# Four of sixteen groups fetched by one-hot matmuls from a table of pixel blocks in SBUF

## What was changed

In the tiles that have no scan beside them (the last 16 of the first three images, all 32 of the last) groups 12 to 15 are no longer gathered. `finish_work` also writes, for these four groups, a table of 256 blocks of 4x4 pixels, each with a border to 5x5 spots of 16 channels. Ahead of the first such tile the table is loaded into SBUF and split into three bf16 parts whose sum is the f32 value. For each point TensorE computes the distance of its block to all 256 blocks (a product of features), ScalarE turns that into a one-hot column, TensorE multiplies the one-hot by the three parts of both halves of the table (6 products of 400 columns per point), and VectorE multiplies the 25 spots by their bilinear weights and sums over three points at a time. To make room, `finish_work` loses its double buffers; the first image's finish is now a phase of the same code (`finish_phase`) in place of `project_phase` and `table_phase`.

```diff
+DENSE_GROUPS = (4, 4, 4, 4)
+FIRST_DENSE = (TILES // 2, TILES // 2, TILES // 2, 0)
...
 def gpsimd(pool):
...
-        gather(0, False)
-        with pool.Fori(1, TILES // 2) as i:
-            gather(i, True)
+        if first:
+            gather(0, 0, POINTS)
+            with pool.Fori(1, first // 2) as i:
+                gather(i, POINTS, POINTS)
+            gather(first // 2, POINTS, sparse)
+        else:
+            gather(0, 0, sparse)
+        with pool.Fori(first // 2 + 1, TILES // 2) as i:
+            gather(i, sparse, sparse)
...
 def tensor(pe):
...
+        def sample_blocks(n):
+            d = n - first
+            pe.wait_ge(rows_ready, d * TRIPLE + TRIPLE)
+
+            def distance(k, c):
+                pe.wait_ge(hot_ready, place(d, k) * BLOCK_CHUNKS + c + 1)
+                nc.tensor.matmul(ps_rows, dense.apart[:, k // TRIPLE, c, :], dense.rows[:, k % TRIPLE],
+                                 start=True, stop=True).then_inc(dist_ready, 1)
+
+            def fetch(k, i):
+                u = k * TRIPLE + i
+                pe.wait_ge(multiplied, place(d, k) * TRIPLE + i + 1)
+                for c in range(BLOCK_CHUNKS):
+                    for part in range(3):
+                        last = nc.tensor.matmul(dense.ps[u % 2][:, 0:SPOTS * GC], dense.hot[:, k % 2, c, i * P:(i + 1) * P],
+                                                dense.parts[:, c, k // TRIPLE, part, :], start=c == 0 and part == 0,
+                                                stop=c == BLOCK_CHUNKS - 1 and part == 2)
+                last.then_inc(dense_ready, 1)
+
+            distance(0, 0)
+            distance(0, 1)
+            for k in range(triples):
+                more = k + 1 < triples
+                pe.wait_ge(hot_ready, place(d, k + 1) * BLOCK_CHUNKS + 1)
+                if more:
+                    distance(k + 1, 0)
+                fetch(k, 0)
+                if more:
+                    distance(k + 1, 1)
+                fetch(k, 1)
+                fetch(k, 2)
...
 def scalar(act):
...
+        def sample_blocks(n):
+            d = n - first
+            for k in range(triples):
+                for c in range(BLOCK_CHUNKS):
+                    act.wait_ge(dist_ready, place(d, k) * BLOCK_CHUNKS + c + 1)
+                    nc.scalar.activation(dense.hot[:, k % 2, c, :], ps_rows, ACT.Relu, bias=dense.nearest[:, c:c + 1],
+                                         scale=-1.0).then_inc(hot_ready, 1)
...
 def vector(dve):
...
+        def sample_blocks(n):
+            d = n - first
+            for k in range(triples):
+                dve.wait_ge(reduced, place(d, k) + 1)
+                for i in range(TRIPLE):
+                    u = k * TRIPLE + i
+                    dve.wait_ge(dense_ready, place(d, k) * TRIPLE + i + 1)
+                    nc.vector.tensor_tensor(dense.product(k % 2)[:, i].rearrange("p (e c) -> p e c", c=GC),
+                                            dense.ps[u % 2][:, 0:SPOTS * GC].rearrange("p (e c) -> p e c", c=GC),
+                                            dense.weight[:, u, :].unsqueeze(2).broadcast_to((P, SPOTS, GC)),
+                                            ALU.mult).then_inc(multiplied, 1)
+                dve.wait_ge(multiplied, place(d, k + 1) * TRIPLE + 2)
+                nc.vector.tensor_reduce(dense.partial[:, k, :],
+                                        dense.product(k % 2).rearrange("p t (e c) -> p c (t e)", c=GC), AX.X,
+                                        ALU.add).then_inc(reduced, 1)
...
-        def unit(r, c, last_round):
+        def unit(r, c, last_round, dense_now, dense_next):
             n = r * ROUND + c + 1
             if not (last_round and c == ROUND - 1):
                 prepare(n + 1, 1 - c % 2, r * (ROUND // 2) + (c + 1) // 2 + 1)
-            combine(n, c % 2, r * (ROUND // 2) + c // 2 + 1)
+            if dense_now:
+                sample_blocks(n)
+            combine(n, c % 2, r * (ROUND // 2) + c // 2 + 1, sparse if dense_now else POINTS,
+                    n - first if dense_now else None)
+            if dense_next:
+                features(n + 1)
...
     scan_phase(nc, "first", (xn, ym, scan_w, 0))
-    project_phase(nc, "project", 0, x, ym, x1, padded1, conv, w)
-    table_phase(nc, "table1", 1, padded1, table1[0], w, True)
+    finish_phase(nc, "finish", finish(0))
```

More of the change, by code:

```diff
@@ L928, in table_phase @@
-def table_phase(nc, name, images, padded_in, table, w, project):
+def table_phase(nc, name, images, padded_in, table, w):
     with ExitStack() as ctx:
@@ L1099, with __init__, allocate, staging @@
 OFFSETS = 3 * POINTS
+BLOCK = 4
+BLOCKS_WIDE = W // BLOCK
+SIDE = BLOCK + 1
+SPOTS = SIDE * SIDE
+BLOCK_CHUNKS = BLOCKS_WIDE * BLOCKS_WIDE // P
+FEATURES = 16
+TRIPLE = 3
+ROUND_ONE = 1.5 * 2 ** 23
+ROUND_EIGHT = 1.5 * 2 ** 26
 ROUND = SCANS
 ROUNDS = TILES // ROUND
-def sample_work(nc, s, conv_in, x1, table, x2, w, image):
+DENSE_GROUPS = (4, 4, 4, 4)
+FIRST_DENSE = (TILES // 2, TILES // 2, TILES // 2, 0)
+class Dense:
+    def __init__(self, groups, first, blocks, w):
+        self.groups, self.first, self.blocks = groups, first, blocks
+        self.apart_words, self.block_words = groups * BLOCK_CHUNKS * P, SPOTS * groups * GC
+    def allocate(self, s):
+        n = self.groups * TAPS
+        self.near_spots = s.sb("near_spots", [P, SIDE])[:, :]
+        self.nearest = s.sb("nearest", [P, BLOCK_CHUNKS])[:, :]
+        self.apart = s.sb("block_measure", [P, self.groups, BLOCK_CHUNKS, P], BF16)
+        self.parts = s.sb("parts", [P, BLOCK_CHUNKS, self.groups, 3, SPOTS * GC], BF16)
+        at = TRIPLE * SPOTS * GC
+        self.weight = self.spare[:, 0, at:at + n * SPOTS].rearrange("p (n e) -> p n e", e=SPOTS)
+        small = self.spare[:, 1, at:]
+        self.block, self.local, self.square = (
+            small[:, j * 2 * n:(j + 1) * 2 * n].rearrange("p (a n) -> p a n", a=2) for j in range(3))
+        small = small[:, 6 * n:]
+        self.near = small[:, 0:2 * n * SIDE].rearrange("p (n e) -> p n e", e=SIDE)
+        self.hat_y = small[:, 2 * n * SIDE:3 * n * SIDE].rearrange("p (n e) -> p n e", e=SIDE)
+        small = small[:, 3 * n * SIDE:]
+        self.partial = small[:, 0:self.groups * TRIPLE * GC].rearrange("p (k c) -> p k c", c=GC)
+        self.feature = s.sb("feature", [P, TAPS, P])
+        self.rows = s.sb("rows", [P, TAPS // TRIPLE, TRIPLE * P], BF16)
+        self.hot = s.sb("hot", [P, 2, BLOCK_CHUNKS, TRIPLE * P], BF16)
+        self.ps = [s.ps(f"ps_dense{j}", [P, BANK]) for j in range(2)]
+    def staging(self, words):
+        return self.spare[:, 0, 0:words]
+    def staged_view(self):
+        return self.staging(self.block_words).rearrange("p (e g c) -> p g e c", g=self.groups, c=GC)
+    def part_view(self, c, part):
+        return self.parts[:, c, :, part, :].rearrange("p g (e c) -> p g e c", c=GC)
+    def product(self, j):
+        return self.spare[:, j, 0:TRIPLE * SPOTS * GC].rearrange("p (t m) -> p t m", t=TRIPLE)
@@ L1107, in sample_work @@
+def sample_work(nc, s, conv_in, x1, table, x2, w, image, dense):
     table = table.rearrange("q (g m) -> (q g) m", g=GROUPS)
@@ L1148, in sample_work, with place @@
     gathered = [s.sem(f"gathered{j}") for j in range(2)]
+    names = ("begun", "consts_loaded", "staged", "high_split", "rest_split", "middle_split", "split_done", "feature_ready",
+             "near_ready", "distant_ready", "hat_ready", "rows_turned", "rows_ready", "dist_ready", "hot_ready", "dense_ready",
+             "multiplied", "reduced")
+    (begun, consts_loaded, staged, high_split, rest_split, middle_split, split_done, feature_ready, near_ready, distant_ready,
+     hat_ready, rows_turned, rows_ready, dist_ready, hot_ready, dense_ready, multiplied, reduced) = (s.sem(n) for n in names)
+    groups, first = dense.groups, dense.first
+    sparse = POINTS - groups * TAPS
+    thin = GROUPS - groups
+    triples = groups * TAPS // TRIPLE
+    dense.spare = smp.quads[:, :, sparse * CORNERS * GC:]
+    def place(d, k):
+        return (d - 1) * triples + k
     stored = [s.sem(f"stored{j}") for j in range(2)]
@@ L1166, in sync, with begin @@
             load(j, j)
-        def unit(r, c, last_round):
+        def begin():
+            if first:
+                sp.wait_ge(y_ready, first)
+            for d, f in ((dense.near_spots, w["spots"]), (dense.nearest, w["nearest"])):
+                sp.dma_start(d, f).then_inc(consts_loaded, 16)
+            sp.dma_start(dense.staging(dense.apart_words), w[f"measure{groups}"]).then_inc(staged, 16)
+            for c in range(BLOCK_CHUNKS):
+                sp.wait_ge(split_done, c + 1)
+                sp.dma_start(dense.staging(dense.block_words), dense.blocks[c * P:(c + 1) * P, :]).then_inc(staged, 16)
+        def unit(r, c, last_round, dense_now, dense_next):
             if not (last_round and c >= ROUND - 2):
@@ L1228, in combine, with features @@
             last.then_inc(product_ready, 1)
+        def features(n):
```

(155 more changed lines are left out.)

449 lines of the change are left out of this document (188 added, 261 removed).

## The program it belongs to

```python
xq = x_nhwc @ w_in + b_in
offset = x1 @ w_off + b_off                       # x1: depthwise conv, norm, gelu
mask = softmax((x1 @ w_mask + b_mask).reshape(N, H, W, G, P))
px, py = locx * Wi - 0.5, locy * Hi - 0.5         # per pixel, group (16) and tap (9)
x0, y0 = floor(px), floor(py)
samp = v00 * (wx0 * wy0) + v01 * (wx1 * wy0) + v10 * (wx0 * wy1) + v11 * (wx1 * wy1)
out = sum over taps of samp * mask                # v..: xq at the four corners, 0 outside
y = out @ w_out + b_out
x = x + y
```

## Where the time went without the edit

| | |
|---|---|
| time, median of 3 runs | 32709.53 us (32706.84 to 32715.55) |
| the profiled execution's own time | 32697.42 us |
| its span | 32695.6 us |
| PE, PEld busy | 12344.0 us (38%), 6116.9 us (19%) |
| DVE busy | 14516.3 us (44%) |
| ACT busy | 6314.1 us (19%) |
| POOL busy | 19823.9 us (61%) |
| mean granted TensorE clock | 0.623 |

### Profiler output for the unedited kernel

The page is one execution under the profiler, slowest core; times in us unless marked ns, Lnnn a source line. Parts: engine busy times, 40 slices in busy tenths (PEclk is TensorE's granted clock), DMA queues, the critical chain, the costliest instruction groups (busy, mean ns, idle before and its releaser), DMA issues. The chain is left out here.

```text
span 32695.6 us, 167776 instructions
## 1 busy us (share of the span) xinstructions
PE 12344.0 (38%) x40680; PEld 6116.9 (19%) x40680; DVE 14516.3 (44%) x19612; ACT 6314.1 (19%) x11085; POOL 19823.9 (61%) x19602
## 2 busy tenths in 40 slices
PE   4667545411335553122455521220000000188855
PEld 1223111100111111011111100110000000178833
DVE  5773666622236664222466632221111211268854
ACT  3441333200013331000233310000000000033333
POOL 0000777777767777777677777777777777435500
PEclk7775666655556665555666655555555555589988
DMA  1001111111111111111111111111111111388811
GB/s 45 4 4 60 31 30 30 34 34 33 44 35 30 30 29 35 35 37 41 32 30 29 30 38 32 41 40 27 27 27 27 27 27 27 110 292 299 298 40 38
DMA packets 1279322, 1764.49 MB, mean 54 GB/s; under 512 B 451196, under 2 KB 747700, under 8 KB 1275252
## 3 DMA queue, kind: packets, MB, share of 16 engines
q0 software_dynamic: 755712, 1209.21, 14.8%
q1 hardware_dynamic: 441780, 404.38, 4.2%
q10 hardware_dynamic: 81216, 144.74, 1.2%
HBM read 1464.42 MB, written 292.52 MB: 54 GB/s over the span
## 5 line engine op out<-in xcount | busy, mean ns | idle before, releaser
L1189 POOL DMA_INDIRECT both_sample_quads<-table,both_sample_index x13824 | 14017.3, 1014 | 4669.9 <-issue 4500.5
L1189 POOL DMA_INDIRECT last_quads<-table,last_index x4608 | 4621.0, 1003 | 1523.0 <-issue 1499.2
L1317 DVE TENSOR_TENSOR both_sample_quads<-both_sample_quads,both_sample_weight 128x9216 f32<-128x9216 f32 x96 | 938.4, 9775 | 5946.2 <-DMA both_sample_quads<-table,both_sample_index 5946.2
L1220 PE MATMUL both_sample_ps_ends<-both_sample_ident,both_sample_y 128*128 128x128 f32 x192 | 66.0, 447 | 9123.9 <-DVE both_sample_y L1321 9123.9
L1317 DVE TENSOR_TENSOR last_quads<-last_quads,last_weight 128x9216 f32<-128x9216 f32 x32 | 312.9, 9779 | 4546.5 <-DMA last_quads<-table,last_index 4546.5
L505 PE MATMUL both_scan_ps_y<-both_scan_read,both_scan_ident 128*128 128x512 f32 x3072 | 2162.6, 794 | 45.5 <-DVE both_scan_read L690 45.5
L1872 POOL DMA_INDIRECT deform_quads<-table,deform_index x1152 | 1146.5, 995 | 1675.1 <-issue 1096.3
L1220 PE MATMUL last_ps_ends<-last_ident,last_y 128*128 128x128 f32 x64 | 22.0, 448 | 5607.7 <-DVE last_y L1321 5607.7
L683 DVE TENSOR_TENSOR_SCAN both_scan_state<-both_scan_decay,both_scan_carry,both_scan_drive 128x512 f32<-128x512 f32 x1344 | 1719.8, 1280 | 283.9 <-DVE both_scan_drive L676 220.7
L1260 ACT ACTIVATE both_sample_y_turned<-both_sample_ps_ends 128x256 f32<-128x256 f32 x96 | 36.8, 383 | 9087.3 <-PE both_sample_ps_ends L1220 9087.3
L1220 PEld LDWEIGHTS both_sample_ps_ends<-both_sample_ident,both_sample_y 128*128 128x128 f32 x192 | 27.7, 203 | 9224.3 <-DVE both_sample_y L1321 9224.3
(11 more groups left out here) (398 smaller groups left out, 26628.2 us busy)
## 6 DMA issues: line engine op xcount, KB each, us to landing
both_sample_quads<-table,both_sample_index POOLq DMA_INDIRECT x13824
table<-table_quads ACTq DMA_DIRECT2D x180, 512.0 KB, 3.1
last_quads<-table,last_index POOLq DMA_INDIRECT x4608, 2.4
table<-both_finish_quads SPq DMA_DIRECT2D x108, 512.0 KB, 2.8
table_win<-padded SPq DMA_DIRECT2D x180, 195.0 KB, 2.6
deform_win<-padded SPq DMA_DIRECT2D x128, 264.0 KB, 6.8
padded<-repad_padded SPq DMA_DIRECT2D x4, 4675.0 KB, 14.0
deform_quads<-table,deform_index POOLq DMA_INDIRECT x1152
```

Source lines behind the costliest of these rows:

```text
L1189: pool.indirect_dma_start(out=smp.quads[:, j, n * size:(n + 1) * size], out_offset=None, in_=table, in_offset=bass.IndirectOffsetOnAxis(ap ...
L1317: chain.link(nc.vector.tensor_tensor(quads.rearrange("p (m c) -> p m c", c=GC), quads.rearrange("p (m c) -> p m c", c=GC), smp.weight[:, j ...
```

## On the chip

Faster: a run takes 9.9% less time than it did.

The kernel after the change takes 29483.13 us (median of 3 runs, 29472.77 to 29490.97), against 32709.53 us before: a ratio of 0.9015, 95% interval 0.9002 to 0.9027, or 3226 us less. The profiled execution took 29472.77 us, its span is 29471.0 us, and the mean granted TensorE clock rose from 0.623 to 0.711.

A forecast was written before the change was run, and what follows sets the result against it. Gather issue on GpSimd was taken as the bound. Gains of 1540 + 500 + 1000 − 100 = 2940 us, up to 3500 with a raised clock, were placed at 3150, giving 29,560 us, between 29,000 and 30,350.

The forecast's parts named there:

- nearly all is won in the last image: Last image, 32 tiles: removing 36 gathers per tile was to win 48 us in each, 1540 us in all.
- The step forecast: Last image: 108 gathers at 1.336 us still end last, so a tile takes 144 us.
- VectorE's own loop: Last image, VectorE's serial loop without the gather wait: 52 − 6 + 10 + 85 = 141 us, just under 144.
- The dense run at about 85 us: TensorE, per dense tile: bf16 products at 0.35 to 0.40 us each, perhaps half of that if the clock rises from 0.53.
- VectorE's 42 us: VectorE's share of a tile's dense work, 36 × 0.5 + 12 × 2.0 us, running beside TensorE's products.
- the spread stretch becomes a loop of 150 to 189 us: Spread stretch: VectorE's loop grows from 100 us; 3 to 42 of 48 us won per tile, about 500 in 24 tiles.
- the forecast for a high clock: Spread stretch: lower end of the loop's range, 150 us per tile, if the TensorE clock is high.
- About 1000 us in the project stretch: Project stretch, lying between last image and spread stretch: about 1000 us won in 24 tiles, with little lost.
- About 100 us for the first finish and the table's preparation: Serial first finish and preparation of the table: an added cost of about 100 us in all.
- The 3150: Whole kernel: the gain in us chosen between the terms' 2940 and up to 3500 with a raised clock.
- The strongest way to slower: Dense tiles: TensorE, ScalarE, VectorE take turns, about 140 us; loops 196 to 244 us, time about 33,800 us; slower given 0.03.

## Afterwards

### Why the prediction was right

**The main cause.** The kernel is faster because GpSimd issues 2880 gathers fewer in stretches where a tile lasted as long as its 144 gathers. With the 36 gathers of a tile put back in the last image, and the dense products still made, its tiles took 192.6 us on average (5970.5 / 31), as before the change (191.5); without them 141.7. With the dense run (a tile's one-hot products with their weighting and sums) taken out instead, the tiles of the last image took 142.3 us, no less. So the gain comes with the gathers, and the one-hot products only have to stay out of the way. Of the 49.9 us per tile, 36 × 1.249 = 45.0 us are the issue of the gathers; the rest is a shorter hold of GpSimd by the shorter multiply and a pause that is gone (the last section).

**That nearly all is won in the last image** (32 × 48 = 1540 us): 31 steps gave 1545 us. The step forecast was 144 us; it is 141.7 on average. VectorE's own loop was forecast at 141 us, just short of the gathers; it is 103 us and leaves a wait of 38 us for them, mostly because the dense run was shorter than the 85 us in that sum.

**The dense run at about 85 us, perhaps half if the clock rises, with VectorE's 42 us beside it.** The half came true for TensorE: at a granted clock of 0.97 it is busy for 41.4 us of the run, and a point's six products take 1.18 us instead of the forecast 2 us and more. But the run takes about 55 us. VectorE is then the longer of the two (12 sums of 2.17 us and 36 multiplies of 0.57 are 46.6 us), and it does not simply run beside TensorE: once in three points it waits 0.80 us for it, some 9 us in all. With a third of the products left out, three points took 4.20 us instead of 4.55. The wait arises since there are only two result banks: TensorE gets one back when VectorE has multiplied it, and during the sum none comes back (read from the program and the trace; more banks were not tried).

**That the spread stretch becomes a loop of 150 to 189 us instead of 144, with about 500 us won.** The loop is 165.4 us, and 569 us were won; the 500 was a value between 72 and 1008 us (24 tiles of 3 to 42 us), so that it came this close is partly luck. The mechanism is as forecast: VectorE's stream has the combination, the features, the convolution, five waits for corner tables and the dense run in one line, and no gather is waited for at its end. The loop is 15 us longer than the forecast for a high clock. The dense run is 55 us where that forecast had 46, and the rest of the chain 110 us (165.4 − 55) where it had 104; the forecast left out that a tile here now writes five corner tables, and 4 and 5 in turn before, which is half a table or 6.3 us more. Taking 17.0 us out of the tables' products alone shortened the step by 17.0 us, to 148.4; taking the dense run out brought it down to 144, where the gathers end last again. This is where the missing part of the possible gain lies: without the dense run these stretches take 613 us less.

**About 1000 us in the project stretch, with little lost.** It was 1173 us: this stretch averages 143.6 us per tile, and with the dense run taken out its 24 tiles took 3457.8 us against 3445.7 with it, so the dense run costs nothing here. All of the 24 × 48 us was won, and the allowance for a loss, some 150 us, was not needed.

**About 100 us for the first finish and the table's preparation.** The sampling starts 126 us later. VectorE's four waits for the products of the block table in that phase are 85.3 us; how the rest divides between the lost double buffers and the other changes was not tried.

**The sum.** The terms gave 2940 us, placed at 3150 for a possible higher clock; measured were 3226. Of the 286 us above the terms, 173 came from the project stretch, 69 from the spread stretch and 57 from the tiles between two images, which had no term. The clock did rise in the dense run, and still the spread stretch won little more than its middle value, for the reasons above. The 3150 was a choice between 2940 and 3500 and no sum of its own, so the closeness of 29,560 to 29,483 us is partly luck; the mechanism is not.

**The strongest way to slower, engines taking turns for 140 us,** didn't occur: in a window of 56 us around the dense run TensorE is busy for 41.4 and VectorE for 45.4 us. The 33,800 us given for it does not follow from its own loops: 4 us in 32 tiles, 52 us in 24 and 100 us for the first finish make about 34,190 us, with no loss in the project stretch counted.

The windows of the kernel after, the dense run of a spread tile, its table stretch, and a dense run of the last image (length; PE, PEld, DVE, ACT, POOL busy; clock; DMA share; GB/s):

```profile
7805.00:7861.00 56.00, 41.42 (x224) 21.49 (x224) 45.42 (x50) 11.60 (x20) 42.29 (x46) 0.97 0.14 27
7890.00:7952.00 62.00, 62.00 (x121) 33.29 (x120) 13.49 (x20) 2.88 (x5) 47.37 (x49) 0.50 0.25 69
23065.00:23122.00 57.00, 39.84 (x224) 20.94 (x224) 45.20 (x50) 11.60 (x20) 43.16 (x46) 0.97 0.14 27
```

The first row and the third are the same run of work, once on the chain that sets the step and once hidden under gathers; only the stretch around it makes it cost 21 us or nothing.

### What to carry to other kernels

Where one engine's issue of many small transfers sets the step, replacing a quarter of them by work on engines that wait wins that quarter until the serial chain of the other engines is as long; work out both per stage, since the same added work is free in one stage and paid in another. For the chain, take the serial waits of the in-order engine, not its busy share: in the spread stretch VectorE was busy for 457 of 800 us and yet its stream set the step. With two result buffers, a long sum on the consumer also stops the producer: TensorE stood idle for 1.00 us in each 4.55 us of the dense run until VectorE had multiplied.

### What the runs showed of the hardware

**A gather is held while VectorE multiplies.** Gathers follow each other every 1.249 us, yet 144 of them took 192 us, not 180. GpSimd's timeline of the kernel before, the gather beside a tile's multiply of 9.76 us (from 24009.05 us) and a pause that comes once in a tile of the last image:

```profile
24009.13 10.50 POOL L1189 DMA_INDIRECT last_quads<-table,last_index  x1 [0.30 <-issue]
...
24161.54 0.94 POOL L1189 DMA_INDIRECT last_quads<-table,last_index  x1 [3.31 <-issue]
```

The same of the kernel after, around the multiply of 7.42 us that starts at 23017.36 us:

```profile
23016.14 0.94 POOL L1081 DMA_INDIRECT last_quads<-table,last_index  x1 [0.31 <-issue]
23017.39 0.94 POOL L1081 DMA_INDIRECT last_quads<-table,last_index  x1 [0.30 <-issue]
23018.64 6.95 POOL L1081 DMA_INDIRECT last_quads<-table,last_index  x1 [0.30 <-issue]
23025.90 0.94 POOL L1081 DMA_INDIRECT last_quads<-table,last_index  x1 [0.30 <-issue]
```

In every tile but an image's last, one gather is held like this: the one that starts at 23018.64 ends just after the multiply does, at 23025.59 us (the one that starts 0.03 us after the multiply is not held). The sum that follows (11.67 us, one input) and the dense multiplies (one input in PSUM) hold none for so long; no other gather of the last image took over 2.5 us. The Trainium skill, "SBUF — State Buffer", section "SBUF: two separate sides", says that a VectorE operation with two SBUF inputs takes the port pair that it shares with GpSimd for its whole length against a GpSimd operation that reads SBUF; the rows above agree, with 6.95 us for one gather. So a tile of 108 gathers is 108 × 1.249 = 135 us of issue and some 6 us of this; one of 144 was 180 us of issue, some 9 us of this and a pause of some 3 us, whose cause was not looked into.

**A fully busy TensorE at the low clock.** In the table stretch above TensorE is busy for 62.00 of 62 us with f32 products of 256 columns, and the granted clock is 0.50 (1.2 GHz); in the dense run before it, busy for 41.42 of 56 us with bf16 products, it is 0.97, nearly all at 2.4 GHz. The busy share of TensorE in a trace doesn't tell its clock; it has to be read from the windows.
